# Softmax sums of two heads in one round of ones, DVE's addition ahead of it, keys turned during the projection, and output weights gated on Pool

### What does this kernel compute?

```python
mod = (_silu(L0_c) @ L0_wmod).reshape(L0_c.shape[0], 6, 1, -1)
sa, ca, ga, sb, cb, gb = (mod[:, 0], mod[:, 1], mod[:, 2], mod[:, 3], mod[:, 4], mod[:, 5])
ga = (2 * (ga >= 0) - 1) * jnp.maximum(jnp.abs(ga), 0.25)
h = _layernorm(x, axis=-1) * (1 + ca) + sa
x = x + ga * _L0_attn_ref(h, L0_attn_w_attn, L0_attn_w_out)
# in _L0_attn_ref:
qkv = x @ w_attn                       # 16 heads of q, one k, one v
q = q * cos + _rotate_half(q) * sin
k = k * cos + _rotate_half(k) * sin
scores = jnp.matmul(q, jnp.swapaxes(k, -1, -2)) * hd ** (-0.5)
attn = jax.nn.softmax(scores, axis=-1)
out = jnp.matmul(attn, v)
return out.transpose(0, 2, 1, 3).reshape(B, T, E) @ w_out
```

### What does the change do?

DVE has a new addition for each unit, `fold`: at step 3 of the next unit it adds pair 15 of `probs` to Pool's sum, after Pool's last step of that unit. ACT waits for it before it writes pair 15 again. Pool's sums get four buffers in place of two, and `add_weights` runs in every second unit: four matmuls of ones, two for each of the two units before, in place of four in each unit. ACT's copy of the sums and the moves behind it go with the pairs of units, too; where a sum event falls away, the score tile ahead of it raises its semaphores by two. In the projection each key tile is turned with the queries of its tile and copied to `k_ext` by DVE in the same iteration. The gating of the output weights goes from DVE to Pool, ahead of the units.

```diff
 COUNT_STEP = 5
+FOLD_STEP = 3
 POOL_FIRST = 4
...
         ps_q = [ps_rep, ps_col]
+        KEYS = D + P
...
                         pool.tensor_tensor(q_rot[n][:, :, lo:hi], co[:, 0:H, lo:hi], si[:, 0:H, lo:hi], op)
-                        last = pool.tensor_tensor(k_rows[:, t, :, lo:hi], spread(co[:, H, lo:hi], 3, 1),
+                        last = pool.tensor_tensor(k_rows[:, n, :, lo:hi], spread(co[:, H, lo:hi], 3, 1),
                                                   spread(si[:, H, lo:hi], 3, 1), op)
...
+            def turn_keys(n, out):
+                return pe.transpose(out, k_rows[:, n, :, :].rearrange("p r d -> p (r d)"), kept.ident[:, :])
...
             def project(t, n, first=False, free=True):
...
                         turn_queries(t - 2, n)
+                        turn_keys(n, ps_qkv[n][0:QROWS, KEYS:KEYS + P])
                 last.then_inc(qkv_done, 1)
...
             pe.wait_ge(rot_used, NT + 2)
-            for g in range(NB):
-                if g >= 2:
-                    pe.wait_ge(kt_split, g - 1)
-                for j in range(TPB):
-                    last = pe.transpose(ps_t[g % 2][0:QROWS, j * P:(j + 1) * P],
-                                        k_rows[:, g * TPB + j, :, :].rearrange("p r d -> p (r d)"), kept.ident[:, :])
-                last.then_inc(kt_done, 1)
+            for n in range(2):
+                last = turn_keys(n, ps_t[n][0:QROWS, 0:P])
+            last.then_inc(kt_done, 1)
...
-            def rotate(t, n):
+            def keep_keys(t, turned):
+                at = bass.ds(t * P, P)
+                low = slice(2 * HD, 3 * HD)
+                ve.tensor_copy(k_ext[0:QROWS, at], turned[0:QROWS, :]).then_inc(kt_high, 1)
+                ve.wait_ge(kt_high, t + 1)
+                ve.tensor_tensor(k_ext[low, at], turned[low, :], k_ext[low, at].bitcast(F32), ALU.subtract).then_inc(kt_split, 1)
...
+            def rotate(t, n, first=False):
                 ve.wait_ge(qkv_done, t + 1)
...
                                      spread(sin, H + 1, 1), ALU.mult).then_inc(rot_ready, 1)
+                if not first:
+                    keep_keys(t - 2, ps_qkv[n][:, KEYS:KEYS + P])
                 ve.tensor_copy(v_ext[:, bass.ds(t, 1), 0:HD], ps_qkv[n][:, (H + 1) * HD:QKV].unsqueeze(1)).then_inc(v_read, 1)
...
-            for g in range(NB):
-                at = slice(g * BLK, (g + 1) * BLK)
-                ve.wait_ge(kt_done, g + 1)
-                ve.tensor_copy(k_ext[0:QROWS, at], ps_t[g % 2][0:QROWS, :]).then_inc(kt_high, 1)
-                ve.wait_ge(kt_high, g + 1)
-                low = slice(2 * HD, 3 * HD)
-                ve.tensor_tensor(k_ext[low, at], ps_t[g % 2][low, :], k_ext[low, at].bitcast(F32), ALU.subtract).then_inc(kt_split, 1)
+            ve.wait_ge(kt_done, 1)
+            for n in range(2):
+                keep_keys(NT - 2 + n, ps_t[n][:, 0:P])
...
         probs = [sb(f"probs{n}", [P, 2 * BLK]) for n in range(PAIRS)]
-        pool_sum = [sb(f"pool_sum{n}", [P, 2 * BLK]) for n in range(2)]
+        pool_sum = [sb(f"pool_sum{n}", [P, 2 * BLK]) for n in range(HPI)]
         acc_copy = [sb(f"acc_copy{n}", [P, BLK]) for n in range(2)]
-        sum_copy = [sb(f"sum_copy{n}", [P, BLK]) for n in range(2)]
+        sum_copy = sb("sum_copy", [P, BLK])
         acc_parts = [sb(f"acc_parts{n}", [P, 4, BLK]) for n in range(2)]
-        sum_parts = [sb(f"sum_parts{n}", [P, 5, BLK // HD]) for n in range(2)]
+        sum_parts = [sb(f"sum_parts{n}", [P, 3, BLK // HD]) for n in range(2)]
         first_parts = [sb(f"first_parts{n}", [P, 2, BLK // HD]) for n in range(2)]
...
-            def move_sums(v, n, g, copied_sums):
+            def move_sums(v, g, copied_sums):
                 sp.wait_ge(exp_done, copied_sums)
-                move(sum_copy[n], sum_parts[g], v, 1, sum_moved[n])
+                for c in range(4):
+                    w = v + c // 2
+                    sp.dma_start(sum_parts[g][w * HD:(w + 1) * HD, c % 2, :], sum_copy[c * HD:c * HD + 1, :]).then_inc(sum_moved, 16)
...
                     move_first(u + 1, (v + 1) % HPI, 1 - n, (s + 1) // HPI % 2)
-                if not first:
-                    move_sums(before, 1 - n, turn_before, sum_event(u - 1) + 1)
+                if not first and s % 2 == 0:
+                    move_sums((s - 2) % HPI, turn_before, sum_event(u - 1) + 1)
                 if last and s <= KC:
...
                         pool.wait_ge(pool_step, u * POOL_STEPS + i - 1)
-                    before = probs[POOL_FIRST] if i == 1 else pool_sum[n]
-                    pool.tensor_tensor(pool_sum[n][:, :], before[:, :], probs[POOL_FIRST + i][:, :], ALU.add).then_inc(pool_step, 1)
+                    before = probs[POOL_FIRST] if i == 1 else pool_sum[v]
+                    pool.tensor_tensor(pool_sum[v][:, :], before[:, :], probs[POOL_FIRST + i][:, :], ALU.add).then_inc(pool_step, 1)
                     if i == POOL_SCALES and v == 1 and not (early and turn == 0):
...
                 pool.iota(blank[:, s, D:D + 1].bitcast(I32), pattern=[[0, 1]], base=T + s * P, channel_multiplier=1).then_inc(blank_ready, 1)
+            pool.wait_ge(wo_loaded, 16)
+            for k in range(KC):
+                pool.tensor_tensor(wo_sb[:, k, :], wo_sb[:, k, :], kept.ga[:, :], ALU.mult).then_inc(wo_ready, 1)
             by_blocks(pool, unit)
...
                         find_factor(u + 1, 1 - n)
+                    if j == PAIRS - 1 and not first:
+                        act.wait_ge(folded, u)
                     for m in range(2):
                         kt = 2 * j + m
-                        if kt == SUM_AT and not first:
-                            copy_sums(u - 1, 1 - n, sum_event(u - 1), SUM_PLACE, group)
+                        if kt == SUM_AT and s % 2 == 0 and not first:
+                            fresh = s % HPI == 2 and not (isinstance(b, int) and b == 0 and s < 2 * HPI)
+                            copy_sums(b * (H // 2) + s // 2 - 1, sum_event(u - 1), SUM_PLACE, b * TURNS + s // HPI if fresh else None)
                         act.wait_ge(s_done, event(u, kt, first) + 1)
                         act.activation(probs[j][:, m * BLK:(m + 1) * BLK], ps_s[:, place_of(kt, first), :],
-                                       ACT.Exp, scale=SCALE).then_inc(exp_done, 1)
+                                       ACT.Exp, scale=SCALE).then_inc(exp_done, 2 if s % 2 and kt == SUM_AT - 1 else 1)
                         ahead, jj = (1, j + LEAD) if j < PAIRS - LEAD else (2, j + LEAD - PAIRS)
...
-            def score(u, v, kt, first):
+            def score(u, v, kt, first, events=1):
                 e = event(u, kt, first)
...
                 pe.matmul(ps_s[:, place_of(kt, first), :], k_ext[:, kt * P:(kt + 1) * P],
-                          q_ext[v][:, :], start=True, stop=True).then_inc(s_done, 1)
+                          q_ext[v][:, :], start=True, stop=True).then_inc(s_done, events)
...
-            def add_weights(u, n, at, place):
+            def add_weights(u, v, at, place):
                 pe.wait_ge(exp_done, at - RING + 1)
-                pe.wait_ge(pool_step, (u + 1) * POOL_STEPS)
-                halves = [probs[kt // 2][:, (kt % 2) * BLK:(kt % 2 + 1) * BLK] for kt in range(2 * POOL_LAST + 2, KT)]
-                halves += [pool_sum[n][:, m * BLK:(m + 1) * BLK] for m in range(2)]
-                for i, moving in enumerate(halves):
-                    c = i % 4
-                    last = pe.matmul(ps_s[HD * c:HD * (c + 1), place, :], v_ext[:, 0, HD:2 * HD], moving,
-                                     start=(i < 4), stop=(i >= len(halves) - 4))
+                pe.wait_ge(folded, u + 1)
+                for c in range(4):
+                    moving = pool_sum[v + c // 2][:, (c % 2) * BLK:(c % 2 + 1) * BLK]
+                    last = pe.matmul(ps_s[HD * c:HD * (c + 1), place, :], v_ext[:, 0, HD:2 * HD], moving, start=True, stop=True)
                 last.then_inc(s_done, 1)
...
                         weigh_group(group - 1)
-                    if j == SUM_VISIT and not first:
-                        add_weights(u - 1, 1 - n, sum_event(u - 1), SUM_PLACE)
+                    if j == SUM_VISIT and s % 2 == 0 and not first:
+                        add_weights(u - 1, (s - 2) % HPI, sum_event(u - 1), SUM_PLACE)
                     if j == O_STEP and s in O_UNITS and not (isinstance(b, int) and b == 0):
...
+            def fold(u, v):
...
+                ve.wait_ge(exp_done, event(u, KT - 1, isinstance(u, int) and u == 0) + 1)
+                ve.wait_ge(pool_step, (u + 1) * POOL_STEPS)
+                ve.tensor_tensor(pool_sum[v][:, :], pool_sum[v][:, :], probs[PAIRS - 1][:, :], ALU.add).then_inc(folded, 1)
...
             def merge_acc(group, g, i):
...
-                for n in range(2):
-                    ve.wait_ge(sum_moved[n], 128 * (group + 1))
+                ve.wait_ge(sum_moved, 128 * (group + 1))
                 ve.wait_ge(first_scaled, group + 1)
...
```

(32 more changed lines are left out.)

### What did one profiled run look like?

One profiled execution on the slowest core, in us unless ns is written; L12 is line 12 of the kernel. 1 busy time (PEld: TensorE's weight loads), 2 busy tenths in 40 slices (PEclk: granted clock), 3 DMA queues, 4 the chain that ended last, 5 costly groups with the idle time before them and its releaser, 6 DMA issues. The chain is left out here.

```text
span 4511.5 us, 76126 instructions
## 1 busy us (share of the span) xinstructions
PE 4336.1 (96%) x21176; PEld 2642.4 (59%) x21176; DVE 3097.0 (69%) x5330; ACT 3096.7 (69%) x6476; POOL 3426.1 (76%) x1793
## 2 busy tenths in 40 slices
PE   6869999999999999999999999999999969999998
PEld 4546666666566666666665666666666535444566
DVE  4457888788788888887887888888878622522222
ACT  1328988899889888988998898889989823100111
POOL 1318999999989989998999899899989930287011
PEclk9979999999999999999999999999999979999999
DMA  4221111010110101100111111011111022232464
GB/s 146 93 86 37 44 46 35 21 43 23 23 40 21 26 21 39 27 22 21 43 23 24 39 22 25 21 39 27 34 34 41 19 70 66 76 120 83 164 181 105
DMA packets 235842, 233.37 MB, mean 52 GB/s; under 512 B 138045, under 2 KB 138045, under 8 KB 234880
## 3 DMA queue, kind: packets, MB, share of 16 engines
q1 hardware_dynamic: 209744, 186.73, 14.6%
q0 software_dynamic: 14848, 17.12, 1.7%
q10 hardware_dynamic: 10800, 24.25, 1.5%
HBM read 132.17 MB, written 86.07 MB: 48 GB/s over the span
## 5 line engine op out<-in xcount | busy, mean ns | idle before, releaser
L648 POOL TENSOR_TENSOR pool_sum<-pool_sum,probs 128x1024 f32<-128x1024 f32 x1152 | 2745.9, 2384 | 107.1 <-ACT probs L717 0.9
L717 ACT ACTIVATE probs<-ps_s 128x512 f32<-128x512 f32 x4096 | 2127.4, 610 | 302.4 <-PE ps_s L758 287.8
L844 DVE TENSOR_REDUCE chunk_max<-ps_max 128x1 f32<-128x512 f32 x3072 | 1927.1, 683 | 457.6 <-PE ps_max L743 449.7
L743 PE MATMUL ps_max<-k_ext,q_ext 96*128 96x512 f32 x4096 | 1764.7, 433 | 44.2 <-ACT unused L692 22.4
L758 PE MATMUL ps_s<-q_ext,k_ext 98*128 98x512 f32 x4096 | 1643.3, 402 | 1.2 <-ACT probs L717 1.0
L743 PEld LDWEIGHTS ps_max<-k_ext,q_ext 96*128 96x128 f32 x4096 | 1265.9, 309 | 644.9 <-ACT unused L692 441.3
L766 PE MATMUL ps_acc<-probs,v_ext 128*32 128x512 f32 x8192 | 991.0, 602 | 1.0 <-ACT probs L717 1.0
L758 PEld LDWEIGHTS ps_s<-q_ext,k_ext 98*128 98x128 f32 x4096 | 795.1, 194 | 22.7 <-ACT probs L717 12.6
L842 DVE TENSOR_REDUCE chunk_max<-ps_max 128x1 f32<-128x1024 f32 x512 | 622.5, 1216 | 21.0 <-PE ps_max L743 20.4
L692 ACT ACTIVATE unused<-ps_max,first_bias 128x1024 f32<-128x1024 f32 x512 | 570.6, 1115 | 20.0 <-ACT first_bias L688 2.0
L766 PEld LDWEIGHTS ps_acc<-probs,v_ext 128*32 128x32 f32 x8192 | 214.9, 110 | 497.5 <-issue 496.2
(11 more groups left out here) (176 smaller groups left out, 2943.6 us busy)
## 6 DMA issues: line engine op xcount, KB each, us to landing
acc_parts<-acc_copy SPq DMA_DIRECT2D x512, 64.0 KB, 2.0
q_ext<-q_part SPq DMA_DIRECT2D x384, 64.0 KB, 1.9
q_part<-early SPq DMA_DIRECT2D x16, 1024.0 KB, 5.6
x_ring<-x SPq DMA_DIRECT2D x64, 256.0 KB, 2.7
wg<-in_L_ffn_w_gate_dram SPq DMA_DIRECT2D x16, 704.0 KB, 5.2
wu<-in_L_ffn_w_up_dram SPq DMA_DIRECT2D x16, 704.0 KB, 7.4
xg<-blank SPq DMA_DIRECT2D x16, 529.0 KB, 3.2
slot_rows<-xg SPq DMA_DIRECT2D x16, 529.0 KB, 3.9
```

The lines of the kernel that those rows point to most:

```text
L648: pool.tensor_tensor(pool_sum[n][:, :], before[:, :], probs[POOL_FIRST + i][:, :], ALU.add).then_inc(pool_step, 1)
L717: act.activation(probs[j][:, m * BLK:(m + 1) * BLK], ps_s[:, place_of(kt, first), :], ACT.Exp, scale=SCALE).then_inc(exp_done, 1)
L743: pe.matmul(ps_max[:, i % 4, :], q_ext[n][0:QROWS, :].rearrange("r (p j) -> r p j", j=TPB)[:, :, j], k_ext[0:QROWS, part * BLK:(part + 1) ...
L844: ve.tensor_reduce(chunk_max[n][:, t, part - 1:part], ps_max[:, i % 4, :], AX.X, ALU.max).then_inc(max_done, 1)
```

### What were the times without the change?

| what | value |
| --- | --- |
| median of 3 runs | 4512.67 us (4509.13 to 4515.82) |
| profiled execution, its own time | 4513.36 us |
| span of the profile | 4511.5 us, mean granted clock of TensorE 0.98 |
| busy: PE matmul | 4336.1 us (96%) |
| busy: PE weight load | 2642.4 us (59%) |
| busy: DVE | 3097.0 us (69%) |
| busy: ACT | 3096.7 us (69%) |
| busy: Pool | 3426.1 us (76%) |
| DVE on the eight rounds of keys | 277.93 to 289.42 us of the span |
| DVE on gating the output weights | 300.30 to 302.80 us |

### Faster or slower?

New time over old: 1.109, so slower.

The changed kernel takes 5004.2 us (four runs, 5003.24 to 5004.97), against 4513.05 us before: 1.109 times as long, 95% interval 1.1074 to 1.1105. The profiled execution has a span of 5003.0 us.

The account below looks back on a forecast made before the run. It took a ring through Pool's end, DVE's addition, the reduction and ACT to bound the kernel: attention from about 3,293 to about 3,765 us, 470 more, less some 12 for keys and gating; 4,970 us predicted, from 4,890 to 5,035.

Parts of the forecast that it names:

- about 4.5 us a unit: Between Pool's end and its next start: addition, reduction, ACT's 1.97 us, with handovers; Pool idles 4.5 us.
- The addition, estimated at 1.2 us: DVE's new addition ahead of step 4's reductions: 1.2 us, estimated from a 1.21 us reduction of as many elements.
- a unit takes 29.3 us: Attention unit after the change: 24.5 us, some 0.35 for Pool's scaling, and 4.5 of idle Pool.
- about 0.7 us more where an output tile is read: The output tile's read on DVE falls into the ring in 28 units, 0.7 us each.
- 24.85 us a unit: Pool's own work in a unit: 24.5 us of additions and some 0.35 for scaling.
- 16 at 24.9 and 112 at 25.8: Attention units before the change, in us each; the forecast gave about 3,293 us for them together.
- the keys and the gating give back 12 us: Keys turned during the projection and gating on Pool save some 12 us.
- the removed rounds of ones would be hidden behind the ring: Matmul queue: one round less every second unit, 0.79 us, 64 times, about 50 us; not gained while Pool waits.
- the ring: Pool's end, DVE's addition, reduction, ACT, Pool's next start: each waits for the one before; attention 470 us longer.
- the other side: Matmuls and exponentials run ahead, absorbing DVE's wait; only savings count: 4,450 us. Faster by over 0.2%: chance 0.06.
- 50 us for the rounds: Matmul queue, every second unit: a removed round of ones is 0.79 us, 64 times, about 50 us.

### Why the kernel became slower, and where the prediction held

The main cause: DVE's new addition, in program order ahead of a reduction on which ACT and then Pool depend, closes a ring through Pool's own end. Pool adds up one head for about 24.5 us, and after that stood idle for about 4.4 us in each unit: its wait ahead of the first addition of a unit grew from 90.6 to 594.8 us over the 128 units, which is the whole growth of that stretch (504.0 us). Nothing in it is a busy engine: DVE is 66% busy, Pool 69%, ACT 62%. With one more reduction put ahead of the addition the kernel took 5149.0 us, 1.1 us more for every unit; with the addition at step 8 in place of step 3 it took 4630.7 us, and Pool's wait was 110.5 us.

Point by point:

- That Pool's end, the addition, the wide reduction of step 4, ACT's sum and an exponential would follow each other, about 4.5 us a unit: the trace has 4.43 us in a usual unit. The addition, estimated at 1.2 us, takes 1.225.
- That a unit takes 29.3 us, and about 0.7 us more where an output tile is read: 29.7 us on the average of 127. The waits were summed nearly right (127 times 4.5 and 28 times 0.7 are 591 us, and 594.8 were measured), though partly by luck: a usual unit waits 4.4 us, but the seam of the loop over blocks (where one turn ends and the next begins) 7.5 to 9.7, five times. The term that was too small is Pool's own work: 24.85 us a unit were taken, and the measured remainder is 3175.6 us over 127, 25.0. The six blocks in the middle do have 24.9, but the first and the last about 25.4, in the kernel before as well, where the forecast took 24.9 for the first 16 units. That is 20 of the 34 us by which the forecast of 4,970 us fell short; the rest is rounding and the waits. The terms that it gave for the units before, 16 at 24.9 and 112 at 25.8, add up to 3,288 us and not to its 3,293.
- That the keys and the gating give back 12 us: made alone they took 13 us off (4498.8 against 4511.5 us on the same chip).
- That the removed rounds of ones would be hidden behind the ring: they are. Two units on end after the change, one with a round and one without, both take 29.0 us. The step that missed is the price of the other side, 4,450 us if DVE's wait were absorbed. It counted 50 us for the rounds as soon as the ring is gone. With the ring cut, and the addition replaced by a reduction that leaves Pool alone, the kernel took 4532.3 us, against 4498.8 us with the rounds of before and the same keys and gating. In the units without an output tile Pool, not the matmul queue, sets the pace: in the kernel before as in that one it starts a usual unit 24.5 us after the last, with no idle time ahead, and less work on TensorE leaves those 24.5 us as they are. Before, 95 of the 127 starts of a unit after the first came without a wait. The 96% that the page before gives for PE hid that. What the removed rounds are worth by themselves in and around the units with an output tile, and at the seams of the loop over blocks, is not shown: there Pool waits longer in the kernel with the reduction (121.1 us in all against 91.1), which makes 30 of the 33 us between the two, and that reduction is itself new on DVE.
- What was not foreseen is that the addition costs Pool time where the two overlap. With the addition at step 8, Pool's nine later additions of a unit took 2854.7 us in all in place of 2743.2. With a reduction of equal length in the addition's place they took 2744.6 us, and the time was 98 us lower. At step 3 this cost does not show, as Pool is idle then.
- The forecast has no term for TensorE's clock. It fell (0.93 mean granted clock after, 0.98 before), and in usual units that is a consequence and costs nothing: units at 0.94 and at 1.00 both take 29.0 us. At the five seams it may cost some of the longer wait; the waits of those five units are together 21 us above five usual ones.

Cutting the ring by one step was not enough. With the addition at step 4 the kernel took 4776.0 us: ACT's wait for the reduction fell from 191 to 26 us in 2,000 us, but the weight loads of TensorE's products then waited 120.6 us, in place of 5.7, for the reductions behind the addition, and Pool's additions grew by 41 us as they ran beside DVE's.

### What carries over to other kernels?

Before an instruction that waits for a late engine is put into an in-order queue, list what stands behind it in that queue and follow each of those forward: if one leads back to the late engine's next start, the whole path becomes idle time of that engine, in every turn, however idle the other engines are. Place it where all that follows has slack longer than the wait, and check with one deliberate delay of known length whether the time grows by its full length. And before work is taken off the engine that looks fullest, look for another whose instructions follow each other without a gap; here that was Pool, and in the units in which it sets the pace the saving was worth nothing.

### What did the runs show of the hardware?

An addition on DVE with both operands in SBUF and an addition on Pool hinder each other. Alone they take 1.22 and 2.38 us; together, with the addition at step 8, the longest of Pool takes 3.47 us and the longest of DVE 3.40, as the instructions by line show (minimum, median, maximum in ns):

```profile
L657 POOL TENSOR_TENSOR pool_sum<-pool_sum,probs x1152: 2337/2387/3474, 338.9 to 3756.2; 128x1024 f32<-128x1024 f32 x192
```

```profile
L875 DVE TENSOR_TENSOR pool_sum<-pool_sum,probs x128: 1211/1491/3401, 365.4 to 3758.7; 128x1024 f32<-128x1024 f32 x128
```

A DVE reduction with one operand in SBUF, of the same length at the same place, left Pool at 2,382 ns. The Trainium skill says (SBUF — State Buffer, Who interferes with whom) that a DVE instruction with two inputs in SBUF contends with a GpSimd instruction that reads SBUF, and one with a single such input does not, outside the modes that use both ports; these runs agree with both halves. They do not show whether it is the second input or the longer output of the addition that matters.

At a seam of the loop over blocks TensorE stands still with no wait that the profile shows: for 3.5 us at one seam before, 3.2 and 3.4 us at two after. What the engine does there wasn't tried. Five units that span a seam took 33 to 35 us after, against 29.0 for a usual one, and at the seam looked at TensorE is on the path. Behind its stop it ran at 1.2 GHz (granted clock 0.50 from 2224.3 to 2232.4 us). Pool ended its unit at 2231.11 us, but DVE's addition started only at 2235.66, behind reductions that had waited 4.01 us for TensorE, and Pool waited 8.28 us in place of the usual 4.43. How much of that is the stop and how much the clock is not shown.
